# Gated linear attention: the second half of each tile reads a state brought up to the tile's middle

## The diff under test

The state products of a tile are split: the first 128 tokens are added first, VectorE adds the decayed state to them and writes that as the mid-tile state SM, and the second 128 tokens are then added on top in the same PSUM buffer for the end state. The second half of the tile reads SM instead of the start state plus the off-diagonal block, so the outputs are grouped by token half (two heads a unit), and the scores need the diagonal blocks only. The keys are no longer scaled to the tile's end: the decay EAC is put on the state when SB is written, and KD is gone. Gates, norms and state products are put in another order. The first and the last tile (s = 0 and s = 15) keep the old form of outputs.

```diff
 def scores(j, s, hp):
+    whole = s in (0, NT - 1)
...
-            E.matmul(ps[:, h2 * 512:h2 * 512 + 256], KT[:, c:c + 128], QT[:, c:c + 256],
+            n = 256 if whole else 128
+            E.matmul(ps[:, h2 * 512 + 128:h2 * 512 + 128 + n], KT[:, c:c + 128], QT[:, c:c + n],
                      start=(kc2 == 0), stop=(kc2 == 1))
...
+def half_out(j, s, u):
+    ps = py(j, f"o{u}")
+    tb, hp = u // 2, u % 2
+    E.wait_ge(s_pm, 2 * s + hp + 1)
+    if tb == 0:
+        E.wait_ge(s_sb, 4 * (s - 1) + 2 * hp + 2)
+    else:
+        E.wait_ge(s_mid, 4 * (s - 1) + 2 * hp + 2)
+    for h2 in range(2):
+        h = 2 * hp + h2
+        for kc2 in range(2):
+            c = 2 * h + kc2
+            st = SB[...] if tb == 0 else SM[...]
+            E.matmul(ps[:, h2 * 512:(h2 + 1) * 512], QT[...], st, start=(kc2 == 0), stop=False)
+        mm = E.matmul(ps[:, h2 * 512:(h2 + 1) * 512], PM[...], v[...], start=False, stop=True)
+    mm.then_inc(s_o, 1)
...
+def state(j, s, h, sk):
+    if sk == 0:
+        E.wait_ge(s_kst[h // 2], 16 * s)
+    else:
+        E.wait_ge(s_mid, 4 * (s - 1) + h + 1)
+    for kc2 in range(2):
+        mm = E.matmul(ps[:, kc2 * 512:(kc2 + 1) * 512], KS[...], V[s % 2][...],
+                      start=(sk == 0), stop=True, skip_group_check=True)
+    mm.then_inc((s_sta, s_st)[sk], 1)
...
 # TensorE, one tile, from the second projection unit on
-v_unit(j, 1); chunk_out(j, s, 1); v_unit(j, 2); chunk_out(j, s, 2); v_unit(j, 3); chunk_out(j, s, 3)
-for n in range(4): g_unit(j, n); state(j, s, n)
-q_unit(j, 0); q_unit(j, 1); k_unit(j, 0); k_unit(j, 1)
+v_unit(j, 1); half_out(j, s, 1); v_unit(j, 2); v_unit(j, 3)
+state(j, s, 0, 0); g_unit(j, 0); state(j, s, 0, 1); state(j, s, 1, 0); g_unit(j, 1); state(j, s, 1, 1)
+half_out(j, s, 2); g_unit(j, 2); state(j, s, 2, 0); g_unit(j, 3); state(j, s, 2, 1); state(j, s, 3, 0)
+q_unit(j, 0); state(j, s, 3, 1); half_out(j, s, 3); q_unit(j, 1); k_unit(j, 0); k_unit(j, 1)
...
 # ScalarE
-norm(j, s, 1); norm(j, s, 2); decay_q(j); v_copy(j, 3, 4 * j + 4); norm(j, s, 3); decay_k(j); gates(j)
+norm(j, s, 1); decay_q(j); v_copy(j, 3, 4 * j + 4); decay_k(j); gate(j, 0); gate(j, 1)
+norm(j, s, 2); gate(j, 2); gate(j, 3); norm(j, s, 3)
...
 # VectorE
+def mid_state(j, s, h):
+    E.wait_ge(s_sta, 4 * (s - 1) + h + 1)
+    E.wait_ge(s_o, 4 * s + (0 if h < 2 else 3))
+    for kc2 in range(2):
+        c = 2 * h + kc2
+        ins = E.scalar_tensor_tensor(SM[...], S[:, c * 512:(c + 1) * 512], EAC[(s - 1) % 3][:, c:c + 1],
+                                     py(j, f"st{h}")[:, kc2 * 512:(kc2 + 1) * 512], ALU.mult, ALU.add)
+    ins.then_inc(s_mid, 1)
...
+def decayed_state(s, h):                # in place of the copy S -> SB
+    for kc2 in range(2):
+        ins = E.tensor_scalar(SB[...], S[...], EAC[s % 3][:, c:c + 1], None, ALU.mult)
...
-for c in range(half * 4, half * 4 + 4):
-    ins = E.tensor_scalar(KD[...], KT[...], EAC[j % 2][:, c:c + 1], None, ALU.mult)
-ins.then_inc(s_kd, 1)
...
-gated(j, s, 0); sums(j); gated(j, s, 1); v_copy(j, 2, 4 * j + 3); gated(j, s, 2); gated(j, s, 3)
-for h in range(4): update(j, s, h)
-queries_keys(j)
+half_gated(j, s, 0); sums(j); half_gated(j, s, 1); v_copy(j, 2, 4 * j + 3)
+mid_state(j, s, 0); end_state(j, s, 0); mid_state(j, s, 1); decayed_state(s, 0)
+end_state(j, s, 1); decayed_state(s, 1); half_gated(j, s, 2); mid_state(j, s, 2)
+end_state(j, s, 2); mid_state(j, s, 3); decayed_state(s, 2); queries(j, 0)
+end_state(j, s, 3); decayed_state(s, 3); half_gated(j, s, 3); queries(j, 1); keys(j)
...
 # SyncE
-for h in range(4): store_o(j - 1, h)
+for u in range(4): store_half(j - 1, u)   # waits s_og >= 8 * s + 2 * u + 2
```

More of the change, by code:

```diff
@@ L75, in build_program @@
             F2 = sb("F2", 2048, F32)
-            KD = sb("KD", 2048, BF16)
+            SM = sb("SM", 2048, BF16)
             KS = sb("KS", 2048, BF16)
@@ L93, in build_program @@
             zb = sb("zb", 1, F32)
-            EAC = [sb("EAC0", 8, F32), sb("EAC1", 8, F32)]
+            EAC = [sb("EAC0", 8, F32), sb("EAC1", 8, F32), sb("EAC2", 8, F32)]
             ssq = sb("ssq", 8, F32)
@@ L138, in build_program @@
             sem("s_z1b"), sem("s_ez"), sem("s_ln"), sem("s_cum"), sem("s_em"), sem("s_eac"), sem("s_ep"))
-        s_va, s_vd, s_sg, s_qe, s_ke, s_kd = sem("s_va"), sem("s_vd"), sem("s_sg"), sem("s_qe"), sem("s_ke"), sem("s_kd")
+        s_va, s_vd, s_sg, s_qe, s_ke = sem("s_va"), sem("s_vd"), sem("s_sg"), sem("s_qe"), sem("s_ke")
+        s_sta, s_mid = sem("s_sta"), sem("s_mid")
         s_pm, s_sq, s_rl, s_rr, s_og, s_ktc, s_su, s_sb = (
@@ L165, in build_program @@
             elif j < NT:
-                names = ["gk", "A0", "A1", "o0", "o1", "o2", "o3", "st0", "st1", "st2", "st3"]
+                names = ["gk", "A0", "A1", "o0", "o1", "st0", "st1", "o2", "st2", "st3", "o3"]
             else:
@@ L219, in scores @@
                         c = (hp * 4 + h2 * 2 + kc2) * 256
-                        mm = E.matmul(ps[:, h2 * 512 + 256:h2 * 512 + 384], KT[:, c + 128:c + 256],
+                        mm = E.matmul(ps[:, h2 * 512:h2 * 512 + 128], KT[:, c + 128:c + 256],
                                       QT[:, c + 128:c + 256], start=False, stop=(kc2 == 1),
@@ L237, in chunk_out @@
                     for sk in range(tb + 1):
-                        bi = tb + sk
+                        bi = (1, 2, 0)[tb + sk]
                         mm = E.matmul(ps[:, tb * 512:(tb + 1) * 512],
@@ L243, in chunk_out @@
                 mm.then_inc(s_o, 1)
+            def half_out(j, s, u):
[6 more added lines that the diff above has]
+                    E.wait_ge(s_mid, 4 * (s - 1) + 2 * hp + 2)
+                v = V[s % 2]
+                for h2 in range(2):
+                    h = 2 * hp + h2
+                    for kc2 in range(2):
+                        c = 2 * h + kc2
+                        st = SB[:, c * 512:(c + 1) * 512] if tb == 0 else SM[:, (c % 4) * 512:(c % 4 + 1) * 512]
+                        E.matmul(ps[:, h2 * 512:(h2 + 1) * 512],
+                                 QT[:, c * 256 + tb * 128:c * 256 + tb * 128 + 128], st, start=(kc2 == 0), stop=False)
+                    mm = E.matmul(ps[:, h2 * 512:(h2 + 1) * 512],
+                                  PM[:, h * 384 + (1 - tb) * 128:h * 384 + (1 - tb) * 128 + 128],
+                                  v[:, tb * 2048 + h * 512:tb * 2048 + (h + 1) * 512], start=False, stop=True)
+                mm.then_inc(s_o, 1)
             def key_transposes(hp):
                 ps = py(1, f"kt{hp}")
-                E.wait_ge(s_kd, hp + 1)
+                E.wait_ge(s_ke, hp + 1)
                 for c4 in range(4):
@@ L251, in key_transposes, with first_state @@
                         c = (hp * 4 + c4) * 256 + sk * 128
-                        mm = E.matmul(ps[:, c4 * 256 + sk * 128:c4 * 256 + sk * 128 + 128], KD[:, c:c + 128],
+                        mm = E.matmul(ps[:, c4 * 256 + sk * 128:c4 * 256 + sk * 128 + 128], KT[:, c:c + 128],
                                       ident[:, :], start=True, stop=True)
                 mm.then_inc(s_kt, 1)
[L256 to L262, removed]
+            def first_state(h):
+                ps = py(1, f"st{h}")
+                E.wait_ge(s_ktc, h // 2 + 1)
                 for kc2 in range(2):
@@ L266, in state @@
                                       KS[:, (2 * h + kc2) * 256 + sk * 128:(2 * h + kc2) * 256 + sk * 128 + 128],
-                                      v[:, sk * 2048 + h * 512:sk * 2048 + (h + 1) * 512],
+                                      V[0][:, sk * 2048 + h * 512:sk * 2048 + (h + 1) * 512],
                                       start=(sk == 0), stop=(sk == 1))
                 mm.then_inc(s_st, 1)
+            def state(j, s, h, sk):
+                ps = py(j, f"st{h}")
+                if sk == 0:
[3 more added lines that the diff above has]
+                for kc2 in range(2):
+                    mm = E.matmul(ps[:, kc2 * 512:(kc2 + 1) * 512],
+                                  KS[:, (2 * h + kc2) * 256 + sk * 128:(2 * h + kc2) * 256 + sk * 128 + 128],
+                                  V[s % 2][:, sk * 2048 + h * 512:sk * 2048 + (h + 1) * 512],
+                                  start=(sk == 0), stop=True, skip_group_check=True)
+                mm.then_inc((s_sta, s_st)[sk], 1)
             def low_rank(j):
@@ L357, in tensor_program @@
             q_unit(0, 0)
-            state(1, 0, 0)
+            first_state(0)
             E.wait_ge(s_ktc, 2)
-            state(1, 0, 1)
+            first_state(1)
             E.wait_ge(s_ke, 2)
@@ L363, in tensor_program @@
             E.wait_ge(s_su, 2)
-            state(1, 0, 2)
+            first_state(2)
             E.wait_ge(s_su, 4)
-            state(1, 0, 3)
+            first_state(3)
             E.wait_ge(s_qe, 1)
@@ L391, in tensor_program @@
                 else:
-                    E.wait_ge(s_su, 8 * (s - 1) + 6)
+                    E.wait_ge(s_su, 8 * s)
                 low_rank(j)
```

(147 more changed lines are left out.)

## The computation

```python
# x: (8, 4096, 1024), one sequence a core; 4 heads, dk 256, dv 512
q, k, v = heads(x @ Wq) * dk**-0.5, heads(x @ Wk), heads(x @ Wv)
gk = heads(log_sigmoid(x @ gk_w1 @ gk_w2 + gk_b2) / 16)
def step(S, inp):                       # scan over the tokens
    S = S * exp(g_t)[..., None] + k_t[..., None] * v_t[..., None, :]
    return S, einsum('bhk,bhkv->bhv', q_t, S)
g = x @ Wg
o = o * rsqrt(mean(o*o) + eps) * g_norm_w * silu(g)
x = layernorm(x + o @ Wo)
x = layernorm(x + ffn(x))               # token shift, sigmoid(xr Wr) * (relu(xk Wk)**2 Wv)
```

## Where the time went without the edit

| | |
|---|---|
| median of 3 runs | 1472.49 us (1471.96 to 1473.16) |
| profiled execution, its own time | 1473.28 us |
| its span, slowest of 8 cores | 1471.8 us (cores 1464.6 to 1471.8) |
| granted TensorE clock, mean | 0.989 to 0.992 |
| TensorE matmul busy | 1419.7 us, 96% |
| VectorE busy | 765.7 us, 52% |
| ScalarE busy | 583.8 us, 40% |
| chain of waits, share on TensorE | 91% |

### Profiler output for the unedited kernel

How to read it: one execution, slowest core, us unless ns; L and a number is a source line. 1 busy time by engine, 2 the same in 40 slices (tenths; PEclk the granted TensorE clock), 3 DMA queues, 4 the chain that set the end, 5 groups by cost and what they waited for, 6 DMA issues and landing times.

```text
span 1471.8 us, 22591 instructions; the slowest of 8 cores (1464.6 to 1471.8 us)
## 1 busy us (share of the span) xinstructions
PE 1419.7 (96%) x8368; PEld 802.4 (55%) x8368; DVE 765.7 (52%) x1321; ACT 583.8 (40%) x890; POOL 100.4 (7%) x105
## 2 busy tenths in 40 slices
PE   4999999999999999999999998899999999999995
PEld 1465646655655655664664663455555555555553
DVE  1137555455455556545545543555555555555553
ACT  1455254255245335336336423333333333333332
POOL 2001000001000100000000000000000000000000
PEclk9999999999999999999999999999999999999998
DMA  9954162216413253203212179644354454544121
GB/s 146 168 112 106 35 119 65 49 46 94 86 37 80 51 87 80 51 29 80 55 33 72 47 184 270 136 101 101 101 111 108 109 119 111 114 133 101 44 44 57
DMA packets 168029, 135.10 MB, mean 92 GB/s; under 512 B 132657, under 2 KB 149297, under 8 KB 165810
## 3 DMA queue, kind: packets, MB, share of 16 engines
q1 hardware_dynamic: 158706, 86.01, 24.5%
q0 software_dynamic: 9216, 47.65, 16.8%
HBM read 91.11 MB, written 44.04 MB: 92 GB/s over the span
## 4 chain that ended last, share of the span: by engine, by line
PE 91%; DMA 3%; DVE 2%; SPq 2%; ACT 1%; issue 1%; POOL 0%; DVEq 0%; ACTq 0%; POOLq 0%
PE PX L182 26%; PE PX L204 14%; PE PY L452 13%; PE PY L494 8%; PE PX L519 7%; PE PX L511 7%; PE PX L192 3%; PE PY L235 3%; PE PY L265 3%; PE PY L239 3%; DMA WV<-wv 2%; SPq L1043 2%; PE PY L216 1%; DMA XB<-x 1%; PE PX L284 1%
## 5 line engine op out<-in xcount | busy, mean ns | idle before, releaser
L182 PE MATMUL PX<-WG,XT 128*128 128x512 bf16 x896 | 202.5, 379 | 0.0
L182 PE MATMUL PX<-WV,XT 128*128 128x512 bf16 x896 | 202.5, 379 | 0.0
L452 PE MATMUL PY<-WO,OT 128*128 128x512 bf16 x896 | 195.7, 379 | 0.0
L182 PEld LDWEIGHTS PX<-WG,XT 128*128 128x128 bf16 x896 | 87.7, 98 | 105.7
L452 PEld LDWEIGHTS PY<-WO,OT 128*128 128x128 bf16 x896 | 87.7, 98 | 102.7
L182 PEld LDWEIGHTS PX<-WV,XT 128*128 128x128 bf16 x896 | 86.1, 98 | 101.6 <-issue 2.4
L756 DVE SCALAR_TENSOR_TENSOR SG<-PY,rms,SG 128x512 bf16<-128x512 f32 x128 | 89.7, 742 | 97.5 <-ACT rms L578 97.5
L770 DVE SCALAR_TENSOR_TENSOR S<-S,EAC,PY 128x512 f32<-128x512 f32 x112 | 78.7, 744 | 98.3 <-PE PY L265 98.3
L494 PE MATMUL PY<-WR,XR 128*128 128x512 bf16 x512 | 116.0, 386 | 4.6 <-DVE XR L893 4.6
L678 ACT ACTIVATE SJ<-U 128x1024 bf16<-128x1024 f32 x32 | 33.8, 1056 | 218.2 <-DVE U L866 218.2
L204 PE MATMUL PX<-XT,WQ 128*128 128x256 bf16 x1024 | 115.5, 274 | 0.0
(11 more groups left out here) (104 smaller groups left out, 1599.4 us busy)
## 6 DMA issues: line engine op xcount, KB each, us to landing
o_scr<-SG SPq DMA_DIRECT2D x64, 256.0 KB, 2.3
XB<-x SPq DMA_DIRECT2D x16, 1024.0 KB, 6.5
out<-W POOLq DMA_DIRECT2D x15, 1024.0 KB, 7.5
XT<-xt POOLq DMA_DIRECT2D x16, 512.0 KB, 7.3
WS<-wo SPq DMA_DIRECT2D x16, 512.0 KB, 6.2
WV<-wv POOLq DMA_DIRECT2D x4, 1024.0 KB, 27.1
WG<-wg POOLq DMA_DIRECT2D x4, 1024.0 KB, 50.5
wo_scr<-WSB SPq DMA_DIRECT2D x16, 256.0 KB, 2.4
```

The costliest lines, as they stand in the source:

```text
L182: mm = E.matmul(ps[:, ng * 512:(ng + 1) * 512], xt[:, kc * 256 + tb * 128:kc * 256 + tb * 128 + 128], w[:, blk * 4096 + kc * 512:blk * 409 ...
L452: mm = E.matmul(ps[:, ng * 512:(ng + 1) * 512], OT[i % 2][:, kc * 256 + tb * 128:kc * 256 + tb * 128 + 128], WO[:, kc * 1024 + ng * 512:kc ...
```

## On the chip

New time over old: 1.0047, so close to no change.

| | before | after |
|---|---|---|
| median of all runs, us | 1473.16 | 1480.95 |
| ratio of the runs to before, 95% interval | | 1.0047, 1.0033 to 1.0061 |
| profiled execution, its own time, us | 1473.28 | 1477.66 |
| its span, slowest core, us | 1471.8 | 1476.1 |
| granted TensorE clock, mean | 0.989 to 0.992 | 0.982 to 0.985 |

Two of the seven runs of the changed kernel and one of the seven before were slow ones, in which the cores of a die show a lower granted clock (1618.65, 1758.4 and 1598.93 us), and the ratio leaves them out. 1.0047 times 1473.16 is 1480.1 us. The profiled execution, 1477.66 us, is the fastest of the changed kernel (the others reach 1482.4), so the two spans differ by 4.3 us and the comparison of the runs by 7. The interval lies above 1: the changed kernel is slower.

What follows compares the result with a forecast made beforehand. The prediction took TensorE, never idle in the first phase, to bound the time there. From 1472.5 us it took 16.5 for the loop and added 11 for the late WO load at the seam: 1467 us, range 1457 to 1477.

Steps and rivals of the forecast that it cites:

- TensorE sets the pace of the loop, and 1.30 us a tile are taken out, some 16.5 us in all.: First-phase loop: TensorE is never idle, so fewer matmuls save 1.30 us a tile, 16.5 us off the total.
- The added work of VectorE and the two further function-table switches of ScalarE hide in the tile.: First-phase tiles: VectorE's extra products and ScalarE's two more switches stay below the tile's 53 us, with inputs ready in time.
- The load of WO is issued some 22 us later, because it stands behind a store that now waits for the tile's last gating.: Seam, SyncE queue: the store of tile 14 waits 21 us longer, so WO's load goes out near 875, not 852.91.
- It lands some 25 us after its issue, and out_proj starts 20 us late.: Seam: WO's load, issued near 875 among other loads, lands near 900, so out_proj starts some 20 us late.
- The later waits of 4.7 and 4.6 us are won back.: After out_proj's late start: the waits for OT and XR are won back, leaving a loss of about 11 us.
- The strongest way to the other side: Seam: WO shares DMA engines with WK2, WV2 and transposes, lands near 912, delays OT and feed-forward; 23 us lost, 1479 us.
- A slower kernel: Whole kernel: the outcome of being slower by over 0.2%, given a chance of 0.18.

## Looking back

### Why the prediction was wrong: the seam cost 21 to 24 us, not 11

The main cause of the measured 7 us loss is that the change delays two loads that the second phase needs first: WO, its first weights, and behind it on the SyncE queue OT, the transposed load of the first tile's outputs. With both put ahead of the last two output stores, which the change makes late, and all else of the change kept, the kernel took 1456.4 us against 1472.9; with the delay alone and nothing else of the change, it took 1493.9. The seam is the passage from the first phase to the second, from the last key units to the first feed-forward key units; WK2 and WV2 are the feed-forward weights that GpSimd's queue loads there, and out_proj is the first work of TensorE in the second phase.

- *TensorE sets the pace of the loop, and 1.30 us a tile are taken out, some 16.5 us in all.* Right. A tile went from 53.8 to 52.5 us, the last key units began 16.6 us earlier in the trace, and with the seam repaired the whole kernel was 16.5 us faster.
- *The added work of VectorE and the two further function-table switches of ScalarE hide in the tile.* Right. VectorE's busy time rose by 48 us and ScalarE's by 40, and in the loop of the changed kernel between 300 and 850 us TensorE waited once, 0.8 us, for VectorE. ScalarE has 60 table loads in place of 32, two more in each of 14 tiles.
- *The load of WO is issued some 22 us later, because it stands behind a store that now waits for the tile's last gating.* Right. It was issued at 858.9 instead of 852.9, in a loop that ran 16.5 us ahead: 22.5 us later.
- *It lands some 25 us after its issue, and out_proj starts 20 us late.* Here the prediction failed. It allowed 5 to 6 us for sharing, timed the start by WO's landing and put nothing for OT. TensorE was free for out_proj at 863.45; WO landed at 890.5, after 31.6 us in place of 19.4, and OT at 894.2, 34.6 us after its issue, so TensorE waited 30.9 us. Some 7 of the 11 us by which the start was missed are WO, the other 4 are OT. The kernel before had shown OT as the later one already: there WO landed 7.5 us and OT 3.9 us before out_proj. What stretched both is what shares the DMA engines with them. With WK2 and WV2 held back until WO had landed, WO took 17.7 us, the wait was 22.0 and the time 7 to 8 us shorter; about 14 us of the wait are theirs, an estimate, since even then they ran beside the tail of OT. The 22 us of that wait are near the 20 that the prediction priced, but not by its route: WO had landed 8.5 us before OT.
- *The later waits of 4.7 and 4.6 us are won back.* Half right. The first was, of the second 2.6 us stayed; 6.7 us came back in place of 9.3. A credit not foreseen was the clock. After the short waits of the kernel before, 32 matmuls took 2.0 and 2.9 us over the usual 6.9 us (903.00 to 911.93 and 925.11 to 934.93); after the one long wait it was 1.4 (894.31 to 902.66). The sum is 30.9 - 6.7 - 3.5 = 20.7, the 20.8 that the trace shows, and the timed runs put it at 21 (delay alone) to 24 us (against the repaired kernel). The size of the clock credit is that of these two cores: in the mean of all eight cores the long wait is 29.4 us, 5.9 us came back of the later waits, the slow matmuls went from 3.7 to 2.4 us, 1.3 us of credit, and the seam lost 22.2 us.
- The strongest way to the other side, *a load that shares the engines, lands near 912 and takes 23 us*, was the case that came nearest, 1479 us forecast for it and 1480 measured. Its mechanism came true, its closeness is in part luck: counted in the kernel before's time, WO landed at 907 and OT at 911, and of the credits the later waits gave 6.7 us in place of 9.3 and the clock 3.5 in place of nothing, which nearly cancel. A slower kernel was given a chance of less than one in five although the prediction itself had read that other loads fill the stretch.

The stretch of the long wait in the changed kernel (columns: stretch, length, busy time of TensorE, weight loads, VectorE, ScalarE and GpSimd, then clock, DMA share, GB/s):

```profile
863.00:895.00 32.00, 1.14 (x9) 0.54 (x6) 1.30 (x2) 0.00 (x0) 0.00 (x0) 0.56 1.02 283
```

The lower mean clock of the changed kernel (0.982 to 0.985) is the wait's doing and not a cause of it: with the loads put back ahead of the stores it was 0.989 to 0.993 again.

The DMA engines are full in the whole wait (share 1.02), at 283 GB/s. WO (4 MB), OT (1 MB), WK2 and WV2 (2 MB each) would take 33 us at that rate, an estimate near the 34.6 us that OT took to land. So what TensorE waited for was, as far as this shows, their throughput. The Trainium skill, "DMA: Bandwidth & Descriptors", section "Issuing engines are not separate DMA queues", says that DMAs started by different engines run on the same 16 DMA engines and interleave. This case agrees: two loads on GpSimd's queue stretched one on SyncE's from 17.7 to 31.6 us.

### What to carry to other kernels

A reordering in a steady loop has a price where the loop ends: follow each store and load of the last iteration down its queue, since an in-order queue hands one late producer on to everything behind it. When a load is moved later, price it by all the bytes that are under way at its new place and by the last of the transfers that its reader needs, and not by the time that it took where the DMA engines were freer. If the steady part has gained and the total has not, the repair can be as small as the order of two stores: here it turned +0.5% into -1.1%.

### What the runs showed of the hardware

A DMA transpose can hold its issuing queue for as long as the traffic around it lasts: the same 256 by 2048 transposed load occupied SyncE's queue 4.7 us when WO was all but landed, 10.7 us in the kernel before, beside the last 9 us of WO, 18.6 us beside WO alone, and 32.5 us beside WO and the two feed-forward loads. Everything behind it on the queue waits as long. In the last three, and with the delay alone, it left the queue 1.5 to 1.6 us after WO had landed; that the landing of WO is what frees it is not shown.

How long a wait was did not tell how many slow matmuls followed it. In the kernel before three cores waited 2.9 to 3.1 us for a transposed load; on two of them the next 32 matmuls took the usual 6.9 us, on the third 9.8. After the waits of 27.5 to 31.0 us in the changed kernel they took 8.0 to 9.7 us, although in such a wait the mean granted clock was 0.56, and 0.50, the level of 1.2 GHz, in its last 15 us.
